# Six picked fields instead of five, layer 3 on VectorE, cross rows through DRAM and a turned, single output store in a DLRM tower

### Which function is being tuned?

```python
e = jnp.stack([tbl_f[ids[:, f]] for f in range(26)], axis=1)        # tables of 1000 to 125000 rows
x1 = einsum('bik,bjk,hij->bhk', e, e, W1) + b1[None, :, None]       # W1 128x26x26
x2 = einsum('bik,bjk,hij->bhk', x1, e, W2) + b2[None, :, None]      # W2 128x128x26
z = concat([x1, x2], axis=1).sum(-1)                                # 256 values a sample
h = concat([z, dense_ctx], axis=1)
h = maximum(h @ W_top1 + b_top1, 0)                                 # 512
h = maximum(h @ W_top2 + b_top2, 0)                                 # 256
y = h @ W_top3                                                      # 1
```

### Which lines change?

Field 11 joins the picked ones, so 20 fields are gathered and 6 picked; the sixth is picked into a free part of the `z` bank and added by an instruction of its own. The block-diagonal operand is cleared by ScalarE with its ones set, and ScalarE rounds the table parts. From tile 2 on, VectorE transposes set W and copies its half of it into `bd` in the midst of the pairs of set A, from `xe`; set W's second transpose moves behind that. Layer 2 is computed with samples on partitions, and bias, ReLU and layer 3 are two VectorE instructions. The cross rows go out to DRAM in one DMA and come back in three, in mid-tile; the ids of the tile after next are spread in mid-tile too. ScalarE packs the folded weights of tile 0. The results of all tiles are turned by one TensorE transpose and stored as 8 rows.

```diff
-FIELDS = (3, 5, 6, 8, 9, 10, 11, 12, 0, 1, 2, 4, 7) + tuple(range(NA, NF))
-PICKED = 5
+FIELDS = (3, 5, 6, 8, 9, 10, 12, 0, 1, 2, 4, 7, 11) + tuple(range(NA, NF))
+PICKED = 6
...
-PICK0_BEFORE = 17
+PICK0_BEFORE = 13
+ROUNDED_BEFORE = (1, 9)
...
+        def picked_parts(f0, f1):
+
+            n = (f1 - f0) * PARTS * K
+            if f0 < BESIDE_H1:
+                return h1_ps[:, f0 * PARTS * K:f0 * PARTS * K + n]
+            c = 2 * P + (f0 - BESIDE_H1) * PARTS * K
+            return z_ps[:, c:c + n]
...
+            def move_first_order(t):
+
+                sp.dma_start(cross_rows.rearrange("(w p) c -> p w c", p=NA),
+                             prod[ONE_A:ONE_A + NA, 0, FIRST_SLOT[1]:FIRST_SLOT[1] + NW, :]).then_inc(cross_out, 16)
+                sp.wait_ge(cross_out, (t + 1) * 16)
+                n = CROSS_A + CROSS_W
+                sp.dma_start(prod[ROWS[0]:P, 0, ONE_SLOT, :], cross_rows[0:CROSS_A, :]).then_inc(cross_in, 16)
+                sp.dma_start(prod[ROWS[1]:ROWS[1] + CROSS_W, 1, ONE_SLOT, :], cross_rows[CROSS_A:n, :]).then_inc(cross_in, 16)
+                sp.dma_start(cross_sb[:], cross_rows[n:, :]).then_inc(cross_in, 16)
...
+                move_first_order(t)
+                if spread:
+
+                    sp.wait_ge(chosen_ready, t + 2)
+                    spread_ids(t + 2)
...
+                                 prod[IN_W:CROSSED, 1, f:f + 3 * EXTRA - 2:3, :]).then_inc(extra_in, 16)
...
+            sp.wait_ge(y_copied, 1)
+            sp.dma_start(out.rearrange("(t s) o -> t (s o)", s=P), y_rows).then_inc(out_done, 16)
...
-            nc.vector.memset(bd[0][:], 0.0).then_inc(cleared_vec, 1)
+            dve.wait_ge(empty_cleared, 1)
+            for g in range(NG):
+                last = nc.vector.memset(empty_bd[K * g:K * g + K, ONE_SLOT, g:g + 1], 1.0)
+            last.then_inc(empty_ready, 1)
...
+            def subtract_part(i):
+
+                dve.wait_ge(split_hi, i + 1)
+                nc.vector.tensor_tensor(whole, whole, small_part(i), ALU.subtract).then_inc(split_rest, 1)
...
+                for f0, f1 in ((0, BESIDE_H1), (BESIDE_H1, PICKED)):
+                    last = nc.vector.tensor_reduce(
+                        emb[par][:, K * (FETCHED[0] + f0):K * (FETCHED[0] + f1)].rearrange("p (f k) -> p f k", k=K),
+                        picked_parts(f0, f1).rearrange("p (f i k) -> p f k i", i=PARTS, k=K),
+                        mybir.AxisListType.X, ALU.add)
+                last.then_inc(picked, 1)
...
+            choose(0, 0, CHUNKS // 2)
+            subtract_part(0)
+            choose(0, CHUNKS // 2)
+            subtract_part(1)
...
-                if x == 1 and not first:
-
-                    for g in range(BD_BY_SCALAR, NG):
-                        last = nc.vector.tensor_copy(bd_part(par, 1, g), own_fields(1)[K * g:K * g + K])
-                    last.then_inc(bd_by_vector, 1)
...
+            def fill_block_diagonal(t, par):
+
+                dve.wait_ge(xe_ready[1], t + 1)
+                dve.wait_ge(bd_cleared, 1 if isinstance(t, int) and t == 0 else 2)
+                for g in range(BD_BY_SCALAR, NG):
+                    last = nc.vector.tensor_copy(bd_part(par, 1, g), xe_part(1, g))
+                last.then_inc(bd_by_vector, 1)
...
+                first = isinstance(t, int) and t < 2
+                if x == 0:
+                    gathers_landed(0, t, par)
+                    dve.wait_ge(picked, t + 1)
+
+                    dve.wait_ge(bd_ready, t)
+                    dve.wait_ge(pairs_ready[1], t)
+                    transpose_set(0, t, par)
+                else:
+                    dve.wait_ge(pairs_ready[0], t + 1)
+                if first and x == 1:
+                    gathers_landed(1, t, par)
+                    transpose_set(1, t, par)
+                transpose_own(x, t, par)
+                if first and x == 1:
+                    fill_block_diagonal(t, par)
...
+                if x == 0 and not first:
+
+                    gathers_landed(1, t, par)
+                    transpose_set(1, t, par)
+                    fill_block_diagonal(t, par)
                 products_of(x, CROSSED, [(N2, N1), (1, N2)], 0, [(1, N1), (0, N2)], N1, [(0, N1), (1, N2)]
                             ).then_inc(pairs_ready[x], 1)
+
+            def finish(t):
+
+                dve.wait_ge(h2_done, t + 1)
+                dve.wait_ge(bt2_wt3_in, 16)
+                nc.vector.tensor_tensor(h2_sum, h2_ps[:, 0:H2], bt2_wt3[:, 0:H2], ALU.add).then_inc(h2_added, 1)
+                dve.wait_ge(h2_added, t + 1)
+                nc.vector.scalar_tensor_tensor(h2_sum, h2_sum, 0.0, bt2_wt3[:, H2:2 * H2], ALU.max, ALU.mult,
+                                               accum_out=y_sb[:, bass.ds(t, 1)]).then_inc(y_ready, 1)
...
+            split_dense_weights()
             add_parts(0, 0)
             form_pairs(0, 0, 0)
-            split_dense_weights()
+            fold_a()
+            split_dense()
+            fold_w()
             form_pairs(1, 0, 0)
             choose(1)
...
+                if first:
+                    n = ADDED_FILL0 + len(VT_OF_W)
+                    pack_w()
+                    empty_vt(ADDED_FILL0, n)
+                    pack_a()
+                    empty_vt(n, TILE1)
...
                 move_last_field(t)
-                if first:
-                    empty_vt(ADDED_FILL0, TILE1)
-
-                else:
-                    empty_h2(t - 1)
+
                 if not last:
                     fill_block_diagonal(0, t + 1, 1 - par)
...
+            def round_tables(i):
+
+                if i:
+                    act.wait_ge(split_rest, i)
+                else:
+                    act.wait_ge(tables_in, 16)
+                copy(small_part(i), whole).then_inc(split_hi, 1)
+
+            act.wait_ge(empty_ready, 1)
+            clear_block_diagonal(0)
+            round_tables(0)
...
-            fill_block_diagonal(1, 0, 0)
+            fill_block_diagonal(1, 0, 0, 0, BD_BY_SCALAR)
+            clear_block_diagonal(1)
...
-            def layer3(t):
-                pe.wait_ge(h2_ready, t + 1)
-                for k in range(C2):
-                    mm = pe.matmul(y_part, wt3_sb[:, k:k + 1], h2_sb[:, k, :], start=k == 0, stop=k == C2 - 1)
-                mm.then_inc(y_done, 1)
+            def layer2_of(k):
+
+                return pe.matmul(h2_ps[:, 0:H2], h1_sb[:, k, :], wt2_sb[:, k, :], start=k == 0, stop=k == C1 - 1)
...
+                pe.wait_ge(y_ready, NT)
+                pe.transpose(z_ps[0:NT, 0:P], y_sb, ident[:]).then_inc(y_turned, 1)
...
+                if not last:
+                    pe.wait_ge(picked, t + 2)
                 interactions(t, 0)
-                if not first:
-                    layer3(t - 1)
...
```

More of the change, by code:

```diff
@@ L47 @@
 PARTS = 3
+BESIDE_H1 = 5
 ONE_SLOT = NA
@@ L316, in dlrm_kernel @@
         h1_done, h1_ready = sem("h1_done"), sem("h1_ready")
-        h2_done, h2_ready = sem("h2_done"), sem("h2_ready")
+        h2_done = sem("h2_done")
         packed_of_a, packed_of_w = sem("packed_of_a"), sem("packed_of_w")
-        last_field_in = sem("last_field_in")
-        cross_in = sem("cross_in")
+        extra_in, last_field_in = sem("extra_in"), sem("last_field_in")
+        cross_out, cross_in = sem("cross_out"), sem("cross_in")
         last_h1_done, last_h1_out = sem("last_h1_done"), sem("last_h1_out")
-        last_h2_out = sem("last_h2_out")
-        y_done, y_ready = sem("y_done"), sem("y_ready")
+        bt2_wt3_in = sem("bt2_wt3_in")
+        h2_added, y_ready = sem("h2_added"), sem("y_ready")
+        y_turned, y_copied = sem("y_turned"), sem("y_copied")
         out_done = sem("out_done")
@@ L357, in xe_part, with small_part @@
             return xe[K * g:K * g + K, :, XE0[x]:XE0[x] + SETS[x]]
+        def small_part(i):
+            return small[0:CHUNK_ROWS, :, :, i, :]
+        def picked_parts(f0, f1):
[4 more added lines that the diff above has]
+            return z_ps[:, c:c + n]
         def own_fields(x):
@@ L378, in _, with move_products @@
             sp.dma_start(wt2_sb[:], wt2).then_inc(mlp_in, 16)
[L380 to L394, removed]
-                    else:
[L396 to L406, removed]
+            def move_first_order(t):
[6 more added lines that the diff above has]
+                sp.dma_start(cross_sb[:], cross_rows[n:, :]).then_inc(cross_in, 16)
+            def move_products(t, spread=True):
                 a, w = slice(FIRST_SLOT[0], FIRST_SLOT[0] + NA), slice(FIRST_SLOT[1], FIRST_SLOT[1] + NW)
@@ L419, in move_products @@
                     sp.dma_start(extra_sb[OWN * i:OWN * i + OWN, :, :],
[L420 to L427, removed]
+                                 prod[IN_W:CROSSED, 1, f:f + 3 * EXTRA - 2:3, :]).then_inc(extra_in, 16)
+            sp.wait_ge(chosen_ready, 1)
+            spread_ids(1)
+            move_products(0)
+            sp.wait_ge(fills, TILE1)
```

(122 more changed lines are left out.)

76 lines of the change are left out of this document (22 added, 54 removed).

### What does the profiler show before the change?

One profiled execution on the slowest core, in us unless ns is written; L12 is line 12 of the kernel. 1 busy time (PEld: TensorE's weight loads), 2 busy tenths in 40 slices (PEclk: granted clock), 3 DMA queues, 4 the chain that ended last, 5 costly groups with the idle time before them and its releaser, 6 DMA issues. The chain is left out here.

```text
span 263.3 us, 6079 instructions
## 1 busy us (share of the span) xinstructions
PE 234.1 (89%) x2277; PEld 220.1 (84%) x2277; DVE 172.3 (65%) x392; ACT 157.5 (60%) x293; POOL 169.6 (64%) x175
## 2 busy tenths in 40 slices
PE   0799608977999999998999999989999999999986
PEld 0456308976999899998999899979998999899985
DVE  7976989999890789078906991599259915950000
ACT  5366873739657465747674766476647664766313
POOL 2787777787777777777777777777777777100000
PEclk9999965999999999999999999999999999999999
DMA  7942100213312330233123312321332123002200
GB/s 255 358 170 59 15 12 14 48 36 61 67 24 59 71 67 15 68 68 71 12 68 66 68 14 67 66 67 15 68 65 63 18 67 62 18 2 54 55 8 1
DMA packets 16337, 16.21 MB, mean 62 GB/s; under 512 B 5577, under 2 KB 13801, under 8 KB 16194
## 3 DMA queue, kind: packets, MB, share of 16 engines
q1 hardware_dynamic: 9746, 11.82, 16.1%
q0 software_dynamic: 5376, 2.76, 8.0%
q10 hardware_dynamic: 1200, 1.43, 1.6%
HBM read 10.03 MB, written 0.00 MB: 38 GB/s over the span
## 5 line engine op out<-in xcount | busy, mean ns | idle before, releaser
L445 POOL DMA_INDIRECT emb<-in_tbl,ids_now x168 | 168.8, 1005 | 54.9 <-issue 50.9
L865 PE MATMUL ring<-bd,pairs 128*91 128x108 f32 (+1 forms) x1024 | 100.1, 260 | 13.3 <-issue 10.0
L865 PEld LDWEIGHTS ring<-bd,pairs 128*91 128x91 f32 (+1 forms) x1024 | 98.0, 168 | 14.9 <-issue 14.8
L722 ACT ACTIVATE prod<-ring 91x432 f32<-91x432 f32 (+1 forms) x128 | 67.4, 529 | 30.3 <-PE ring L865 29.8
L576 DVE TENSOR_TENSOR pairs<-own,xe 128x896 f32<-128x896 f32 (+1 forms) x64 | 54.1, 913 | 0.3
L722 ACT ACTIVATE bd<-xe 32x416 f32<-32x416 f32 x50 | 48.3, 966 | 9.5 <-DVE xe L554 7.9
L879 PE MATMUL z_ps<-prod,vt 128*128 128x128 f32 x416 | 49.7, 277 | 1.9 <-DMA extra_sb<-prod 1.1
L879 PEld LDWEIGHTS z_ps<-prod,vt 128*128 128x128 f32 x416 | 47.6, 192 | 3.8 <-issue 2.2
L509 DVE TENSOR_REDUCE emb<-h_ps 128x160 f32<-128x480 f32 x8 | 5.2, 656 | 51.1 <-PE h_ps L904 43.2
L501 DVE TENSOR_SCALAR chosen<-ids_across,row_of 125x640 bf16<-125x640 int32 x64 | 31.7, 566 | 0.0
L1027 PE MATMUL ring<-w1s,w2t 128*128 128x365 f32 x52 | 19.8, 539 | 8.9 <-DVE w1s L530 8.4
(11 more groups left out here) (68 smaller groups left out, 158.3 us busy)
## 6 DMA issues: line engine op xcount, KB each, us to landing
emb<-in_tbl,ids_now POOLq DMA_INDIRECT x168
ids_across<-in_picked_ids SPq DMA_DIRECT2D x8, 320.0 KB, 3.7
extra_sb<-prod SPq DMA_DIRECT2D x24, 78.0 KB
prod<-prod SPq DMA_DIRECT2D x8, 175.5 KB
w2t<-in_L_rec_W SPq DMA_DIRECT2D x1, 1216.0 KB, 10.5
cross_sb<-prod SPq DMA_DIRECT2D x72, 6.5 KB
prod<-prod SPq DMA_DIRECT2D x8, 143.0 KB
wt_sb<-in_W_top SPq DMA_DIRECT2D x2, 512.0 KB, 12.6
```

The source lines that it names most:

```text
L445: pool.indirect_dma_start(out=emb[par][:, K * f:K * f + K], out_offset=None, in_=tables[f][:, :], in_offset=bass.IndirectOffsetOnAxis(ap=i ...
L722: return nc.scalar.activation(dst, src, ACT.Copy)
L865: mm = pe.matmul(tile_bank(t, m)[0:ROWS[x], u * NJ * NG:(u + 1) * NJ * NG], pairs[:, s, ROW0[x]:ROW0[x] + ROWS[x]], bd[par][:, s].rearrang ...
```

### How fast was the old version?

| | before |
|---|---|
| time, median of 3 runs | 266.23 us |
| profiled execution, time / span | 265.31 us / 263.3 us |
| TensorE matmul busy | 234.1 us (89%), 2277 instructions |
| VectorE busy | 172.3 us (65%) |
| ScalarE busy | 157.5 us (60%) |
| GpSimd busy | 169.6 us (64%) |
| gathers on GpSimd | 168, mean 1005 ns, 50.9 us of issue time between them |
| VectorE's idle time before adding the picked parts | 51.1 us, 43.2 of it put down to the picks on TensorE |
| TensorE idle before products, put down to VectorE's copies into `bd` | 3.4 us in 5 waits |

### Did it help?

Run time went down by 3.0%.

The changed kernel takes 258.88 us (median of four runs, 257.41 to 258.90) where the kernel before takes 266.63 us (four runs, 265.81 to 267.37). The ratio is 0.970, with a 95% interval of 0.966 to 0.974: 7.75 us faster. All medians in this document are of undisturbed executions; one of the ten of the kernel with VectorE's old order (270.12 us) was a slow one and is left out.

What follows compares the result with a forecast made beforehand. The prediction took a loop of TensorE and VectorE, not one busy engine, as the bound from tile 1 on. The loop's -2 us and the end's -1 us, with 0.4 given back, sum to -2.6 us: 263.6 us, between 260.8 and 266.2.

Steps and rivals of the forecast that it cites:

- The loop: From tile 1 on, TensorE and VectorE alternate; a tile goes from 26.70 to about 26.35 us, six steps giving -2 us.
- TensorE's half: From a tile's products to the end of the picks: 16.00 us, plus 0.37 us for the sixth field's picks.
- VectorE's half: From the picks to the next products: 10.70 us, plus some 0.25 us of second reduction, less a transpose and gather wait.
- The step that failed: In VectorE's chain, moving set W's copies only shifts work; the second transpose (about 0.7 us) and 0.32 us gather wait leave.
- 0.32 us wait for gathers: In VectorE's chain, this wait goes each tile, since GpSimd loses one of 21 gathers a tile.
- VectorE's copies into the block diagonal: Moving set W's two copies ahead of the last pair products shifts work inside the same chain; no saving was claimed.
- only lengthens that wait: Beside VectorE's chain, taking layer 3 (about 0.6 us) from TensorE only lengthens its 0.75 us wait for the last copies.
- Tile 0: Earlier gathers and lighter folding gain about 1 us on VectorE, but tile 1 still starts at 70.7 us, give or take 1.5.
- The mechanism that was named: In tile 0, ScalarE packs, empties the weights and issues the last field's DMAs before filling tile 1's block diagonal.
- The end: The wait for cross rows, put down to a 1.84 us DMA, goes: about -1 us, of which 0.4 comes back.
- the turned output: At the kernel's end, it gives back 0.4 us of the gain of about 1 us.

### Why was the prediction wrong?

**The main cause of the outcome.** The kernel before stood against three limits of nearly the same length in each tile, and the change lowers all three at once. They are the loop of TensorE's work up to the picks and VectorE's chain behind them, TensorE's own work, and GpSimd's stream of gathers. A tile went from 26.64 to 25.49 us, and six such steps are 6.9 us of the gain. Each of the three is needed. With VectorE's old order and old copies put back alone a tile took 26.83 us and the kernel 267.06 us. With five picked fields put back alone, so with one gather more, a tile took 26.69 us and the kernel 264.96 us. With two matmuls of layer 3's size put back on TensorE alone a tile took 26.01 us and the kernel 261.17 us. The changed kernel takes 258.88 us. Two parts were also tried alone in the kernel before, and neither brought the gain: the faster copies gave 265.50 us beside 266.22 us, no measurable difference, and the sixth picked field gave 268.46 us, slower. VectorE's new order and the removal of layer 3 were not tried alone there.

**The direction was right, the time was not.** The forecast was 263.6 us, between 260.8 and 266.2; the measured 258.88 us lies below that. The loop was to give 2 us in six steps and gave 6.9. The method, a loop that is TensorE's half up to the picks plus VectorE's half behind them, was sound, and TensorE's half was sized well: forecast 16.37 us, measured 16.34.

**The step that failed: that only the second transpose of set W (one of the two halves of the fields), about 0.7 us, and a 0.32 us wait for gathers leave VectorE's half of the loop, so that a tile goes from 26.70 to 26.35 us.** VectorE's half was forecast at about 10 us and measured 9.08 us. The largest term that was missing is VectorE's copies into the block diagonal, the operand by which TensorE multiplies the pairs. The forecast let them keep 1.84 us; reading from the other of two buffers with the transposed embeddings, `xe` instead of `own`, they take 1.12 us. In the old place of the order they took 1.14 us from the new source and 1.83 us from the old one, so it is the source. With the old order kept and only the source new, the kernel took 263.78 us, which puts 3.3 us on the source and 4.9 us on the earlier place. Part of the latter is that ScalarE's half of the copies, too, starts earlier: in the old order, with VectorE's copies short, the products waited 0.7 to 0.9 us a tile for ScalarE's.

**That taking layer 3 from TensorE "only lengthens that wait" was wrong.** It followed from the step above. With VectorE's half nearly a microsecond shorter than forecast, TensorE's own work became a limit in the same tile, and 0.52 us of matmuls put back made each tile 0.52 us longer, 3.1 us in six tiles; the whole took 2.3 us more, since its tile 1 started 1.6 us earlier. Without waits TensorE's work in a tile was 25.95 us before, so with layer 3 left in place no shorter VectorE chain could have brought a tile to 25.45 us.

**The gathers were sized by a wait that the trace showed in one tile, 0.32 us.** In the kernel before that wait fell from 0.56 us in tile 1 to nothing from tile 5 on, so it is not a term of each tile. Nor does it measure what the gathers cost: a wait shows how far one limit stands behind another, not how far the loop could go if the other were gone. In the kernel before GpSimd issued its 168 gathers one behind the other, 1.3 us apart on average, from 5.6 to 224.3 us, and tile 7 started 6.3 us after the last of them. With one gather more a tile the changed kernel issued its last at 224.54 us, started tile 7 6.1 us after it, waited 1.2 to 1.7 us ahead of the products from tile 3 on, and lost 6.1 us. So with 168 gathers tile 7 could hardly start before 230 us, also with the shorter work of VectorE and TensorE. The Trainium skill ("Perfetto Trace Analysis", section "Identifying the Most-Contended Engine") tells the reader to take the engine with the highest occupancy first, and calls GpSimd's occupancy a fair measure of how close it is to its limit. Here the measurement decides otherwise: GpSimd was busy 64% of the span before and TensorE 89%, and yet one gather a tile was worth 6.1 us.

**Tile 0 and the end.** The forecast had tile 1 start at its old 70.7 us, give or take 1.5; in the profile it started at 73.01 us. Of the 2.3 us, 1.6 are TensorE's clock in that execution: it was granted 0.50 (1.2 GHz) from 16 to 18 us, and with the same prelude and 1.00 (2.4 GHz) there, in the run with matmuls put back, tile 1 started at 71.43 us. So the change itself costs about 0.7 us, and the forecast of this term stands. The mechanism that was named is there: ScalarE finishes the weights, issues the last field's DMAs until 66.87 us, and only then copies tile 1's block diagonal until 72.8 us. The end was forecast to give about 0.6 us net and gave 1.8 us. TensorE no longer waits for the cross rows, of which the last landed 24.4 us after the start of tile 7's products, nor 0.76 us for the extra rows ahead of the second interactions, which now have a semaphore of their own; all of the last tile's interactions end after 23.4 us instead of 25.4. The steps behind them, with the turned output among them, grew by 0.15 us, where 0.4 was forecast. These readings are from the traces; the way of the cross rows, the semaphore, the turned output and ScalarE's new work in tile 0 were not tried alone.

### What carries over to other kernels?

Where several engines reach a handover within half a microsecond of each other, price a change by the period that each engine alone would need, and not by the wait that the trace shows. Remove one limit and the next one stands there; remove all and the gain can exceed the sum of the waits (here 6.9 us in six tiles, where TensorE had waited 3.4 us in all ahead of the products). A low busy share does not clear an engine, and an engine that never pauses need not be a limit: GpSimd issues gathers without a pause before and after the change. Look at how far its last instruction lies ahead of the work that needs it: 6.3 us before, where it was a limit, and 12.7 us after, where nothing waited for it. And do not carry the duration of an instruction over to a version that reads from another buffer.

### What did the runs show of the hardware?

VectorE's copy of 32 partitions x 416 f32 into the block diagonal took 0.92 us when it read from `own` and 0.56 us when it read from `xe` (means of the kernel before and of the changed kernel). The destination and the count are the same. With the old order kept, where only the source differed, it was 0.91 and 0.55 us. The two sources differ in two things: `own` lies in PSUM, the memory that TensorE writes its results to, with the 416 elements of a partition in one run; `xe` lies in SBUF, the memory that also holds the block diagonal, with rows of 13 at a pitch of 38 elements. The Trainium skill ("VectorE: DVE Perf Modes", section "What auto-detection actually checks") says that a copy with one source takes a faster two-port mode where source and destination are in SBUF and their outermost dimensions are both even or equal. By it only the copy from `xe` can take that mode, and the order of the two durations agrees. Reading from `own` is not slow in itself: a copy of as many elements a partition from `own` into `pairs`, which is written in runs of 13 where the block diagonal is written at a pitch of 4 elements, took 0.59 us in both kernels. No run changed the memory of the source, its layout and the layout of the destination one at a time, so how much each gives stays open.
